# Six banks for the late transposed scores, results by tile for the last experts, and the second expert layer added into the output by scatter

## The edit

- Transposed scores from the 102nd on take six banks in turn (0 to 5) instead of three; the attention products and what follows them change between banks 7 and 6 from the 13th pair of blocks on.
- For the last two experts, TensorE signals each tile of results by itself, and the middle tile is in another bank; VectorE and GpSimd work tile by tile for all experts.
- In the second expert layer x, with expert 0's part in it, is stored to `out` once the token loads have been issued; GpSimd waits for that store and then scatters the results of experts 1 to 7 into `out` with addition, leaving out rows whose number is past the last token. The read-back, the additions on VectorE and the final store are gone, and so is the filling of the second `ex_out` with zeros.
- `w1` and `w2` hold all eight experts. They are loaded once, between the maxima rows of the attention stage. The second `ex_in` is filled after the first layer's logits.

```diff
+
+WIDE = 102
+SIX = 13
+
+
+def bank_T(n):
+
+    return 4 + n % 3 if n < WIDE else (n - WIDE) % 6
+
+
+def before_T(n):
+
+    return max((m for m in range(n) if bank_T(m) == bank_T(n)), default=None)
+
+
+def bank_V(i):
+    return 6 if i >= SIX and i % 2 else 7
+
+
+def before_V(i):
+    return max((j for j in range(i) if bank_V(j) == bank_V(i)), default=None)
+
+
+def bank_Y(e, j):
+
+    return e % 2 if e >= E - 2 and j == 1 else 6 + e % 2
...
-        w1, w2 = sb("w1", [D, 2, FF]), sb("w2", [P, 2, FC * D])
+        w1, w2 = sb("w1", [D, E, FF]), sb("w2", [P, E, FC * D])
         hT = hidden[:, 0:2 * TOK].rearrange("p (b c t) -> p b c t", b=2, c=FC)
...
             for f in range(2)]
-        w1_in, w2_in = ([sem(f"{n}_loaded{b}") for b in range(2)] for n in ("w1", "w2"))
+        w_in = [sem("expert0_loaded"), sem("experts_loaded")]
         returned = [sem(f"experts_returned{c}") for c in range(NCH)]
...
             "ssm_bias", "ssm_proj", "delta", "ssm_b", "ssm_c", "abs", "exp_abs", "log1p", "softplus", "a_bar", "ch", "ssm_y", "x3", "aneg"))
-        dve_step, pool_step, act_step, out_done = sem("dve_step"), sem("pool_step"), sem("act_step"), sem("out_stored")
+        dve_step, pool_step, act_step, out_stored = sem("dve_step"), sem("pool_step"), sem("act_step"), sem("rows_stored")
...
+            def weights1(e):
+                sp.dma_start(w1[:, e, :], a["W1"][e]).then_inc(w_in[min(e, 1)], 16)
+
+            def weights2(e):
+                sp.dma_start(w2[:, e, :].rearrange("p (c d) -> p c d", c=FC), a["W2"][e].rearrange("(c p) d -> p c d", p=P)).then_inc(w_in[min(e, 1)], 16)
+
...
                 maxima_rows(i)
-                if 6 <= i < 12:
-                    constants(3 * (i - 6), 3 * (i - 5))
-
-            for f in range(2):
+                if 3 <= i < 14:
+                    constants(2 * (i - 3), 2 * (i - 2))
+                if i % 2 == 1:
+                    weights1(i // 2)
+                else:
+                    weights2(i // 2)
+
+            def zeros(f):
                 sp.dma_start(ex_in[f][0:SLOTS, :], a["empty"]).then_inc(zeroed[f], 16)
-                sp.dma_start(ex_out[f][0:TOK, :], a["zeros"]).then_inc(zeroed[f], 16)
+                if f == 0:
+                    sp.dma_start(ex_out[f][0:TOK, :], a["zeros"]).then_inc(zeroed[f], 16)
+
+            zeros(0)
+            sp.wait_ge(f_sems[0]["lg"], 1)
+            zeros(1)
...
-
-                def weights1(e):
-
-                    if e == 2:
-                        sp.wait_ge(S["h0"], FC * NCH)
-                    elif e > 2:
-                        sp.wait_ge(S["h"], FC * (e - 2))
-                    sp.dma_start(w1[:, e % 2, :], a["W1"][e]).then_inc(w1_in[e % 2], 16)
-
-                def weights2(e):
-                    if e == 2:
-                        sp.wait_ge(S["y0"], NCH)
-                    elif e > 2:
-                        sp.wait_ge(S["y"], e - 2)
-                    sp.dma_start(w2[:, e % 2, :].rearrange("p (c d) -> p c d", c=FC), a["W2"][e].rearrange("(c p) d -> p c d", p=P)).then_inc(w2_in[e % 2], 16)
...
-                if f == 1:
-                    sp.wait_ge(f_sems[0]["y"], E - 1)
-                for e in range(2):
-                    weights1(e)
-                    weights2(e)
                 sp.wait_ge(S["scattered"], 16 * NT)
...
                     tokens(e)
-                weights1(2)
-                weights2(2)
-                for e in range(1, E - 2):
-                    weights1(e + 2)
-                    if e + 3 < E:
-
-                        sp.wait_ge(S["gt"], e)
-                        sp.wait_ge(S["number"], e)
-                        tokens(e + 3)
-                    weights2(e + 2)
-
-                sp.wait_ge(S["x0"], 1)
+                for e in range(4, E):
+                    sp.wait_ge(S["gt"], e - 3)
+                    sp.wait_ge(S["number"], e - 3)
+                    tokens(e)
+
+                if f == 1:
+                    for c in range(NCH):
+                        sp.wait_ge(S["x0"], c + 1)
+                        sp.dma_start(ov[:, TPC * c:TPC * (c + 1), :], x[:, TPC * c:TPC * (c + 1), :]).then_inc(out_stored, 16)
+                    sp.wait_ge(S["yg_out0"], 16 * len(CAPT) * ((E - 1) // 2))
+                    sp.wait_ge(S["yg_out1"], 16 * len(CAPT) * (E // 2))
+                    return
+                sp.wait_ge(S["x0"], NCH)
                 sp.wait_ge(S["yg_out0"], 16 * len(CAPT) * ((E - 1) // 2))
...
+            ov = a["out"].rearrange("n (t p) d -> p (n t) d", p=P)
             experts(0)
             experts(1)
-            ov = a["out"].rearrange("n (t p) d -> p (n t) d", p=P)
-            for c in range(NCH):
-                sp.wait_ge(f_sems[1]["x"], c + 1)
-                sp.dma_start(ov[:, TPC * c:TPC * (c + 1), :], x[:, TPC * c:TPC * (c + 1), :]).then_inc(out_done, 16)
-            sp.wait_ge(out_done, 16 * NCH)
...
-                pool.wait_ge(zeroed[f], 16 * 2)
+                pool.wait_ge(zeroed[f], 16 * (2 - f))
                 for t in range(NT):
...
                 for e in range(1, E):
-                    pool.wait_ge(S["yg"], e)
                     for j, (at, m) in enumerate(CAPT):
-                        nc.gpsimd.indirect_dma_start(ex_out[f], bass.IndirectOffsetOnAxis(ap=number[0:m, e, j:j + 1], axis=0), yg[0:m, e % 2, j, :], None).then_inc(S[f"yg_out{e % 2}"], 16)
+                        pool.wait_ge(S["yg"], len(CAPT) * (e - 1) + j + 1)
+                        at_row = bass.IndirectOffsetOnAxis(ap=number[0:m, e, j:j + 1], axis=0)
+                        if f == 1:
+                            rows = a["out"].rearrange("n t d -> (n t) d")
+                            if e == 1 and j == 0:
+                                pool.wait_ge(out_stored, 16 * NCH)
+                            nc.gpsimd.indirect_dma_start(rows, at_row, yg[0:m, e % 2, j, :], None, bounds_check=TOK - 1, oob_is_err=False,
+                                                         compute_op=ALU.add).then_inc(S[f"yg_out{e % 2}"], 16)
+                            continue
+                        nc.gpsimd.indirect_dma_start(ex_out[f], at_row, yg[0:m, e % 2, j, :], None).then_inc(S[f"yg_out{e % 2}"], 16)
...
                     for r in range(HALF):
-                        got = bank[4 + (2 * u + r) % 3][:, 0:2 * KEYS].rearrange("p (g k) -> p g k", g=2)
+                        got = bank[bank_T(2 * u + r)][:, 0:2 * KEYS].rearrange("p (g k) -> p g k", g=2)
                         nc.scalar.activation(prT[:, b % RING, c, 2 * r:2 * (r + 1), cols], got[:, :, cols], ACT.Exp).then_inc(exp_ok, 1)
...
                     act.wait_ge(o_back, i)
-                nc.scalar.copy(oT[:].rearrange("p g q -> p (g q)"), bank[7][:, 0:2 * P]).then_inc(oT_ok, 1)
+                nc.scalar.copy(oT[:].rearrange("p g q -> p (g q)"), bank[bank_V(i)][:, 0:2 * P]).then_inc(oT_ok, 1)
...
                 dve.wait_ge(o_back, i + 1)
-                back = bank[7][:, 2 * P:].rearrange("p (n w) -> p n w", w=32)[:, :, 0:PAIR].rearrange("p n (m w) -> p n m w", m=2)
+                if i > 0:
+                    dve.wait_ge(on_ok, i)
+                back = bank[bank_V(i)][:, 2 * P:].rearrange("p (n w) -> p n w", w=32)[:, :, 0:PAIR].rearrange("p n (m w) -> p n m w", m=2)
                 V.reciprocal(rden[:], back[:, :, :, DH]).then_inc(rden_ok, 1)
...
                     ins = V.scalar_tensor_tensor(x[:, t, :], y_sb[:, t, :], at_zero[:, t:t + 1], x[:, t, :], ALU.mult, ALU.add)
-                ins.then_inc(S["x0"], 1)
+                    if t % TPC == TPC - 1:
+                        ins.then_inc(S["x0"], 1)
                 if f == 0:
...
                         numbers(e + 1)
-                    dve.wait_ge(S["y"], e)
                     if e >= 3:
...
                     for j, (at, m) in enumerate(CAPT):
-                        ins = V.tensor_tensor(yg[0:m, b, j, :], bank[6 + b][0:m, D * j:D * (j + 1)], b2[0:m, D * e:D * (e + 1)], ALU.add)
-                    ins.then_inc(S["yg"], 1)
-                dve.wait_ge(S["x0"], 1)
+                        dve.wait_ge(S["y"], len(CAPT) * (e - 1) + j + 1)
+                        V.tensor_tensor(yg[0:m, b, j, :], bank[bank_Y(e, j)][0:m, D * j:D * (j + 1)], b2[0:m, D * e:D * (e + 1)], ALU.add).then_inc(S["yg"], 1)
+                if f == 1:
+                    return
+                dve.wait_ge(S["x0"], NCH)
                 for c in range(NCH):
...
                     pe.wait_ge(max_in[i % 4], 64 * (i // 4 + 1))
-                if u >= 1:
-                    pe.wait_ge(exp_ok, 2 * u - 1)
-                out = [bank[4 + (2 * u + r) % 3] for r in range(HALF)]
+                for n in (2 * u, 2 * u + 1):
+                    if before_T(n) is not None:
+                        pe.wait_ge(exp_ok, before_T(n) + 1)
+                    elif n >= WIDE and n % 2 == 0:
+                        pe.wait_ge(neg_ok, 2 * NBLK - 1 + (n - WIDE) // 2)
```

(30 more changed lines are left out.)

## The program it belongs to

```python
x = x + attention(layernorm(x))     # 16 heads of 8, each token sees 64 tokens on either side
x = x + ffn(layernorm(x))
x = x + selective_ssm(layernorm(x)) # convolution of 4 taps, scan over the tokens
x = x + ffn(layernorm(x))           # the same weights again

def ffn(x, router_w, W1, b1, W2, b2):          # E = 8 experts, 128 -> 512 -> 128
    final_e = route(tokens, router_w)          # top 1, at most 320 tokens for each expert;
                                               # the tokens over that go to expert 0
    for e in range(E):
        h = relu(tokens @ W1[e] + b1[e])
        y = h @ W2[e] + b2[e]
        out = out + where(final_e == e, y, 0)
```

## Where the time went without the edit

| | us |
|---|---|
| time, median of 3 runs (lowest, highest) | 442.7 (441.87, 442.99) |
| the profiled execution, its own time | 439.57 |
| its span in the profile | 437.8 |
| TensorE busy | 329.2 (75%) |
| VectorE busy | 226.4 (52%) |
| ScalarE busy | 178.4 (41%) |
| GpSimd busy | 122.0 (28%) |
| mean granted TensorE clock | 0.834 of full |

### One profiled run, no edit

The page is one execution under the profiler, slowest core; times in us unless marked ns, Lnnn a source line. Parts: engine busy times, 40 slices in busy tenths (PEclk is TensorE's granted clock), DMA queues, the critical chain, the costliest instruction groups (busy, mean ns, idle before and its releaser), DMA issues.

```text
span 437.8 us, 10337 instructions
## 1 busy us (share of the span) xinstructions
PE 329.2 (75%) x4342; PEld 241.3 (55%) x4342; DVE 226.4 (52%) x638; ACT 178.4 (41%) x369; POOL 122.0 (28%) x147
## 2 busy tenths in 40 slices
PE   0765798888867787689999960680697689999940
PEld 0433466666645584467868750320684467777840
DVE  5369877777711617994171114238717993231112
ACT  4461167666774453013263311656252013264300
POOL 7321100000040230066214463600200066224460
PEclk9898579999998957589999995596556589999995
DMA  8999500120039300011235416000000011244316
GB/s 208 173 204 202 117 5 5 32 58 9 5 107 312 89 0 0 2 32 43 68 100 166 125 59 201 0 0 0 0 1 1 1 38 38 76 150 145 116 36 195
DMA packets 36446, 34.17 MB, mean 78 GB/s; under 512 B 6208, under 2 KB 31344, under 8 KB 36240
## 3 DMA queue, kind: packets, MB, share of 16 engines
q1 hardware_dynamic: 34032, 29.10, 25.5%
q0 software_dynamic: 2368, 4.41, 3.1%
HBM read 21.62 MB, written 9.86 MB: 72 GB/s over the span
## 4 chain that ended last, share of the span: by engine, by line
PE 51%; DVE 28%; ACT 9%; DMA 4%; issue 3%; POOL 2%; SPq 2%; POOLq 0%; DVEq 0%
PE psum L1080 7%; PE psum L1060 6%; PE psum L925 5%; PE psum L1013 5%; DVE stacks L713 5%; DVE stacks L711 4%; PE psum L871 4%; PE psum L1004 4%; ACT split L442 3%; DVE negm L590 3%; PE psum L884 3%; PE psum L838 3%; ACT xn L401 3%; PE psum L852 2%; PE psum L827 2%
## 5 line engine op out<-in xcount | busy, mean ns | idle before, releaser
L442 ACT ACTIVATE split<-psum 128x384 f32<-128x384 f32 (+1 forms) x128 | 54.1, 474 | 35.6 <-PE psum L884 35.5
L590 DVE TENSOR_REDUCE negm<-psum 128x4 f32<-128x768 f32 (+1 forms) x64 | 56.4, 918 | 15.6 <-PE psum L884 15.5
L373 POOL DMA_INDIRECT ex_out<-yg,number x42 | 39.4, 939 | 63.3 <-DVE yg L767 54.1
L368 POOL DMA_INDIRECT ex_in<-xn,slot_i x32 | 33.7, 1053 | 75.8 <-DVE slot_i L730 67.3
L474 ACT ACTIVATE stacks<-psum,b 128x512 f32<-128x512 f32 x32 | 22.0, 687 | 69.4 <-PE psum L1004 69.4
L871 PE MATMUL psum<-band,eye 64*64 64x256 bf16 x448 | 36.2, 311 | 15.8 <-ACT split L442 8.6
L827 PE MATMUL psum<-ident,xn 128*128 128x128 f32 x64 | 17.2, 422 | 38.9 <-ACT xn L401 38.9
L884 PE MATMUL psum<-stacks 64*64 64x192 bf16 (+1 forms) x1024 | 45.1, 262 | 0.2 <-issue 0.2
L491 ACT ACTIVATE stacks<-psum,b 128x320 f32<-128x320 f32 x56 | 29.5, 527 | 34.2 <-PE psum L1060 33.8
L1080 PE MATMUL psum<-w,stacks 128*128 128x128 f32 (+1 forms) x336 | 42.6, 280 | 0.0
L401 ACT ACTIVATE xn<-x,ln_shift,ln_rstd 128x128 f32<-128x128 f32 x64 | 26.3, 483 | 39.7 <-DVE ln_shift L555 39.5
(11 more groups left out here) (146 smaller groups left out, 497.0 us busy)
## 6 DMA issues: line engine op xcount, KB each, us to landing
w<-in_W SPq DMA_DIRECT2D x32, 256.0 KB, 3.1
stacks<-split SPq DMA_DIRECT2D x24, 128.0 KB, 4.2
stacks<-split SPq DMA_DIRECT2D x12, 256.0 KB, 6.7
ex_in<-in_empty SPq DMA_DIRECT2D x2, 1128.8 KB, 9.4
stacks<-ex_out SPq DMA_DIRECT2D x8, 256.0 KB, 3.7
xg<-ex_in SPq DMA_DIRECT2D x28, 64.5 KB, 2.1
x<-in_x SPq DMA_DIRECT2D x4, 256.0 KB, 3.4
stacks<-in_zero_row SPq DMA_DIRECT2D x2, 512.0 KB, 7.8
```

The costliest lines, as they stand in the source:

```text
L368: nc.gpsimd.indirect_dma_start(ex_in[f], bass.IndirectOffsetOnAxis(ap=slot_i[:, t:t + 1], axis=0), xn[:, t, :], None).then_inc(S["scattere ...
L373: nc.gpsimd.indirect_dma_start(ex_out[f], bass.IndirectOffsetOnAxis(ap=number[0:m, e, j:j + 1], axis=0), yg[0:m, e % 2, j, :], None).then_ ...
L442: nc.scalar.activation(prT[:, b % RING, c, 2 * r:2 * (r + 1), cols], got[:, :, cols], ACT.Exp).then_inc(exp_ok, 1)
L590: V.tensor_reduce(negm[:, (b // 2) % 2, b % 2, :, 2 * c:2 * (c + 1)], psum[:, 2 * (u % 2):2 * (u % 2) + 2, 0:2 * KEYS].rearrange("p r (g k ...
```

## Forecast, written ahead of the run

GpSimd's scatters were taken to limit the end, and neither TensorE nor ScalarE the last score blocks. Savings 2.5 + 1.4 + 6.8 = 10.7 us, less 2 given back, leave 8.7 of 442.7: 434.0 us, range 427.5 to 440.

## Measured

Slower: a run takes 2.3% more time than it did.

The changed kernel takes 451.81 us (450.82 to 452.57) beside 442.34 us (441.87 to 442.99): a ratio of 1.0229, 95% interval [1.0196, 1.0263]. It is slower by 9.5 us, where 434.0 was forecast. The profiled execution took 452.57 us and has a span of 450.8 us; that of the kernel before was, at 439.57, 2.8 us quicker than its median, so the spans lie further apart (13.0 us) than the medians.

What follows compares the result with a forecast made beforehand.

Steps and rivals of the forecast that it cites:

- The removed tail: End of the kernel: without read-back, additions and final store it ends 2.2 us plus 0.5 after the last scatter starts.
- The scatter's interval: Second expert layer's end: GpSimd is the limit, its scatters with addition following each other every 1.26 us, counted 20 times.
- a later landing: Scatters with addition read DRAM before writing; with two result buffers this holds up the next results: 2 us given back.
- strongest way to be slower: The adding, bounds-checked scatter takes GpSimd 1.9 us instead of 1.26, 13 us more, about 446 us; chance of slower 0.08.
- The late start: Second expert layer: scatters wait for x's store, queued behind the last token load, so begin near 403 instead of 391.03.
- the working for the end alone: Scatters from near 403, 20 x 1.26 + 2.2 + 0.5 us, end at about 431: 6.8 us saved, not eleven.
- The results by tile: End of the first expert layer: signalling by tile closes GpSimd's 1.73 us gap before expert 6's first scatter, saving 1.4 us.
- The six banks: Last seven score blocks, about 121 to 138 us: six banks let TensorE and ScalarE overlap, saving 2.5 us.
- The moved weight loads: Attention stage: they share the queue with the maxima rows, made about three blocks ahead, so no effect was expected.
- The rest as a whole: Everything but the new end: 2.5 us from six banks and 1.4 us from results by tile, 3.9 us.

## Review

### Why the prediction was wrong

**The main cause.** The kernel became slower by 9.5 us because its end became a serial chain on GpSimd, and the addition made each link of it dearer. An indirect scatter that adds keeps GpSimd busy for 1.56 us and not for 0.96, so 21 of them start every 1.83 us and not every 1.25. With the addition taken out and all else left, one execution took 437.3 us instead of 451.8; with the addition kept and the limit on the row number taken out, 451.4; with both taken out, 438.5. By its intervals alone the addition is worth 20 x (1.83 - 1.245) = 11.7 us in this place: more than the whole loss. The times of those single executions lie 12.8 and 14.5 us apart, with and without it; 3.5 of the 14.5 us are an earlier first scatter.

The scatters of the changed kernel, by duration in ns (least, median, greatest) and by the first and the last start:

```profile
L397 POOL DMA_INDIRECT out<-yg,number x21: 1424/1564/1615, 406.0 to 442.7; - x21
```

The same line with plain scatters reads 896/957/962, from 404.5 to 429.4 us.

**What the end as a whole costs.** With the end of before put back and the rest as changed, the kernel took 437.75 us, 1.2% less than the kernel before [0.9838, 0.9932]. The changed kernel takes 2.3% more, so the new end costs 1.0229 / 0.9885 = 3.5%, about 15 us; less the 5.6 us that the rest of the change saves, that is the 9.5 us measured. The traces of the changed kernel and of the one with the old end account for it: their spans are 450.8 and 436.3, 14.5 us apart.

| | us |
|---|---|
| first scatter at 406.03 instead of 391.13; at the plain interval, GpSimd would start the last one at 430.9 instead of 424.28 | +6.7 |
| 20 intervals of 1.83 instead of 1.245 us | +11.7 |
| from the start of the last scatter to the end: 8.1 instead of 12.0 | -3.9 |
| sum | +14.5 |

**The removed tail: right in kind, mis-sized.** The prediction took away all that stood behind the last scatter (from its start at 425.52 to the end at 437.8) and let the kernel end 2.2 us after that start, with half a microsecond for the finish. It took 8.1. One step that failed is that the kernel ends with the landing of the last scatter: GpSimd's closing drain runs on for 6.1 to 6.2 us after its last scatter's work, in the kernel before, in the changed one, and in the one with plain scatters alike. In the kernel before it was hidden behind the read-back, the additions and the store; so of the 12 us removed only 4 could be had. The trace of before had that drain, with its end at 432.5 us, 5 us ahead of the end of the span.

**The scatter's interval: the step whose failure cost most.** The sum took the 1.26 us of the plain scatter for the one that adds, and gave 2 us for a later landing. The landing did grow, from 2.2 to 3.2 us, but the path didn't wait for it: with two result buffers, VectorE did, and GpSimd was still idle for no more than 0.31 us between scatters, though before four of them the profile has VectorE's results as what came last. What grew was the issue, and that counted 20 times: 11.4 us beyond the forecast's 1.26. The prediction named this as its strongest way to be slower, at 1.9 us and 446 us, and was near in the interval (1.83). (Its 13 us more on its 434.0 make 447.) But it left no more than 0.08 for any slower outcome, though no row priced the operation in either direction, and 21 of them stand on the path of the end: that should have widened the range.

The Trainium skill's "Perfetto Trace Analysis" (section "DMA Instruction — SWDGE (GPSIMD)") says that the end recorded for such an instruction is when GpSimd's processors have written the last descriptor, not when the data has moved. By that, the 1.56 us are the making of descriptors. What the traces show beside it: 21 scatters made 2576 packets with addition and 672 without. 2576 is 21 x 16 + 7 x 320, one packet for each row and 16 more for each scatter, where the plain ones make 32 each. Why the making takes longer stays open, and the number of packets alone doesn't explain it: by this count the addition makes 112 packets more for 128 rows and 48 more for 64, but GpSimd's extra time is 0.60 and 0.52 us. The Trainium skill's "Collectives: The Full Stack" (section "Stop ④ — SDMA + CCE: where bytes move and the add happens") calls the addition in the DMA's data path free, for the transfers of a collective. For rows of 512 bytes scattered by index, the measurement decides: 0.6 us more of GpSimd's time for each scatter and 1.0 us more to the landing.

**The late start: right, and 3 us short.** The prediction saw that no scatter may start before x is stored, that this store stands behind the last token load, and that GpSimd would be the limit from there: near 403 us. It was 406.03. Half of the 3.0 us are TensorE's: its granted clock fell to half in this execution at the start of the long matmuls (0.50 from 362 to 364 us, where the trace of the kernel before has 1.00), and the experts began 1.5 us later. The other half lies around the store: 5.3 us from its first issue to its landing instead of 4.8, 0.9 from there to the first scatter (405.13 to 406.03), where nothing was counted, and 1.6 for the loads ahead of it instead of 1.3. With the store moved ahead, behind the token load of expert 4, the first scatter came 10.9 us earlier, the span fell by the same 10.9, and the kernel took 441.6 us, level with before (0.998 [0.9952, 1.0007]). So even an early start does no more than pay for the addition and the drain.

**In sum,** by the working for the end alone the span would have ended at 431, and it ended at 450.8: 3.0 us for the start, 20 x (1.83 - 1.26) = 11.4 for the interval and 5.4 for the drain make 19.8.

**The results by tile: right.** 1.4 us were forecast for the first expert layer. The idle time before expert 6's first scatter fell from 1.73 to 0.30 us, in the second layer too. With the old end, 33.6 us pass from the first layer's first scatter to its last, and 35.0 in the kernel before: 1.4 us. In the second layer it is 33.2 and 34.5.

**The six banks: right in kind, mis-sized.** 2.5 us were forecast. They let ScalarE be busy for 7.57 of 8 us in the last blocks. But from the eleventh of the 16 attention products, just ahead of the first use of six banks, to ScalarE's first work on the output of attention, the trace of before takes 28.1 us (the first fence below), that of the changed kernel 27.0 (the second), four others with six banks up to 27.4, and the sixth, where the clock was at half for the last products too, 28.6:

```profile
115.99 1.45 PE psum L925 x64
...
144.13 0.69 ACT stacks L465
```

```profile
119.03 1.44 PE psum L961 x64
...
145.99 0.70 ACT stacks L492
```

That is about 1 us, beside a single trace of the kernel before. Against a greater gain stands a hole: ahead of the next-to-last attention products TensorE stands for 4.3 to 5.1 us in every trace with six banks. The program's waits for them stand ahead of their first weight load, and that is done early in the hole, so no result that they need is missing, and the trace shows no other reason. In the trace with the old end and three banks throughout that hole is absent, but its granted clock was at 0.66 to 0.68 in that stage, and its times don't settle the banks' worth. The changed kernel's DMA queues show a packet of instructions in the hole, between 136 and 139 us:

```profile
q8 instruction: 1, 0.02, 2.2%
```

That TensorE waited for it is a guess that no run tested; the kernel before has such a packet between 134 and 138 us, and no hole.

**The moved weight loads: not shown to be free.** Nothing was expected of them, and TensorE waits for the maxima rows for 1.7 us in all with them, and 1.7 without. But from the first to the eleventh attention products, at a granted clock of 1.00 throughout, the trace of before takes 54.9 us (61.02 to 115.92) and all seven traces with the moved loads take longer: 56.3 in the changed kernel (62.64 to 118.96), 55.9 to 56.3 with six banks, 57.2 with three. So what the banks bring is lost again ahead of them. The DMA share of this stretch rises from 0.09 to about 0.25; the change also puts more waits before each group of transposed scores. Whether either of these costs the time is open.

**The rest as a whole.** The forecast had 3.9 us for it; the kernel with the old end saves about 5.6 us of medians, with an interval from 3 to 7 us. That the two numbers are near isn't borne out part by part: the spans of the two traces, 437.8 and 436.3, are 1.5 us apart, as the profiled execution of the kernel before was 2.8 us quicker than its median, and the stages above give 1.3 to 1.4 us for each expert layer, while ScalarE's first work on the output of attention starts at 144.3 and 144.1 us: nothing is gained there.

### What to carry to other kernels

An indirect DMA that adds is another operation than one that copies: price its issue on GpSimd, and ask whether those issues stand in a chain. Before a last stage is taken away, look at what was already running beside it: the end then falls to whatever ends next, here GpSimd's drain, 6.1 to 6.2 us behind its last scatter's work, and it is found in the trace of before as the queue's last instruction. And where other work waits for a store, issue that store as soon as its data is there; a place behind the token loads of three more experts in the same queue cost 11 us.

### What the runs showed of the hardware

- Scatters of 128 rows of 512 bytes keep GpSimd busy for 0.96 us plain, 0.98 with a limit on the row number and 1.56 with addition. For 64 rows it is 0.90, 0.91 and 1.42: the addition's extra is nearly the same for half the rows (0.52 and 0.60).
- Scatter to landing, as the median of 21: 2.2 us plain or with the limit, 3.2 to 3.3 with addition.
- GpSimd's drain at the end of the program ends 6.1 to 6.2 us after its last scatter's work, whether the scatters add or not.
- With addition the packets go with the rows: 2576 packets for 21 scatters (7 x 320 rows, and 16 for each scatter) against 672 (32 for each scatter).
